# The equality matrix of stage 0's last round set between VectorE's steps of the softmax, and the masks of stage 1 beside it

## The edit

In the last round of stage 0, the cast of the indices and the pieces of the equality matrix leave `dve_slot_step`, the end of the step. `dve_slot_early(g)` stands ahead of the maxima and makes the cast (g = 0) or piece g - 1; `dve_slot_late(g)` stands between the maxima and the inverse of the sums and makes the masks of stage 1 (g = 0) or piece 7 + g (g = 1 to 6). The last step, which has no maxima, makes pieces 6, 7, 14 and 15 after its copy of the turned probabilities. The preparations of stage 2 stay where they were. The products of stage 1 wait once for all 16 pieces.

```diff
+        def dve_masks():
+            dve.wait_ge(loaded["w1"], 16 * 10)
+            dve.tensor_tensor(mask16[:, :, :], row_mask[:, :, :], pair_mask[:, :].unsqueeze(1).to_broadcast([P, B, P]),
+                              ALU.max).then_inc(dve_own, V.up())
+            dve.wait_ge(dve_own, V.now())
+            dve.tensor_scalar(mask16[:, :, :], mask16[:, :, :], NEG, None, ALU.mult).then_inc(aux2_ready.sem, 1)
...
+                fills = last and s == 0 and builds
+                if fills:
+                    dve_slot_early(g)
                 if scored:
                     dve_max(u + c.near, near % 2, 4, c.scale)
+                    if fills:
+                        dve_slot_late(g)
                     dve_recip(u + c.near, near % 2, 4)
+                elif fills:
+                    dve_slot_late(g)
                 dve.wait_ge(out_ready.sem, out_ready.at(u + 1))
...
             if g == 0:
-                dve.wait_ge(loaded["w2"], 16 * 7)
-                dve.tensor_copy(index_f, index_all).then_inc(dve_own, V.up())
                 dve.tensor_copy(index_ownf, index_own).then_inc(dve_own, V.up())
...
-            dve_equal(g)
-            dve_equal(8 + g)
+
+        def dve_slot_early(g):
+            if g == 0:
+                dve.wait_ge(loaded["w2"], 16 * 7)
+                dve.tensor_copy(index_f, index_all).then_inc(dve_own, V.up())
+            else:
+                dve_equal(g - 1)
+            if g == 7:
+                dve_equal(7)
+                dve_equal(14)
+                dve_equal(15)
+
+        def dve_slot_late(g):
+            if g == 0:
+                dve_masks()
+            elif g < 7:
+                dve_equal(7 + g)
...
             pe.wait_ge(atoms_by_dve, slot_weights_ready)
+            pe.wait_ge(equal_ready, CH)
             for i in range(CH):
-                pe.wait_ge(equal_ready, 2 * (i % 8) + 1 + i // 8)
...
-                if s == 1:
-                    dve.wait_ge(loaded["w1"], 16 * 10)
-                    dve.tensor_tensor(mask16[:, :, :], row_mask[:, :, :],
-                                      pair_mask[:, :].unsqueeze(1).to_broadcast([P, B, P]),
-                                      ALU.max).then_inc(dve_own, V.up())
-                    dve.wait_ge(dve_own, V.now())
-                    dve.tensor_scalar(mask16[:, :, :], mask16[:, :, :], NEG, None, ALU.mult).then_inc(aux2_ready.sem, 1)
+                if s == 1 and not builds:
+                    dve_masks()
```

More of the change, by code:

```diff
@@ L579, in step @@
                     dve_stats(b * c.ns, c.ns)
-                if last and s == 0 and builds:
+                if fills:
                     dve_slot_step(g)
```

## The computation

```python
# stage 0: causal attention, 16 heads of width 128, f32
x = x + attn(layernorm(x), W_Q, W_K, W_V, W_O, b_Q, b_K, b_V, b_O)
# stage 1: attention to ctx, 32 heads of width 8; a key is masked by a row mask or a pair mask
x = x + xattn(layernorm(x), ctx, mask_pair, mask_row, Wq, ...)
# stage 2: experts; the weights of 2048 slots go to places mask_idx of a 256 x 256 matrix
deltas   = softmax(expert_atom_weights) @ atoms
weighted = deltas * sigmoid(importance)               # 8 experts x 2048 slots
contrib  = segment_sum((xt[:, mask_idx % 256] * vals).T, mask_idx // 256)
```

## Where the time went without the edit

| | before |
|---|---|
| time, median of 3 runs | 2111.81 us (2102.28 to 2112.59) |
| the profiled execution: time, span | 2109.82 us, 2108.0 us |
| busy over the span: PE, DVE, ACT, POOL | 1904.8, 1109.9, 738.4, 451.0 us |
| chain of work that ended last, by engine | PE 79%, DVE 10%, issue 4%, ACT 4% |
| 150 to 250 us (stage 0, rounds before the last): PE, DVE busy; granted clock | 100.00, 46.53 of 100.00 us; 1.00 |
| 255 to 360.7 us (last round, entry to stage 1): PE, DVE busy; granted clock | 83.61, 63.65 of 105.70 us; 0.89 |

### One profiled run, no edit

How to read it: one execution, slowest core, us unless ns; L and a number is a source line. 1 busy time by engine, 2 the same in 40 slices (tenths; PEclk the granted TensorE clock), 3 DMA queues, 4 the chain that set the end, 5 groups by cost and what they waited for, 6 DMA issues and landing times.

```text
span 2108.0 us, 33550 instructions
## 1 busy us (share of the span) xinstructions
PE 1904.8 (90%) x11343; PEld 1489.6 (71%) x11343; DVE 1109.9 (53%) x2089; ACT 738.4 (35%) x2820; POOL 451.0 (21%) x500
## 2 busy tenths in 40 slices
PE   7999986998989849997999899999989975979998
PEld 6999975555455535556999789889769973656775
DVE  4444556676657656544666544444431128785444
ACT  2222212675047633223555422222223323552222
POOL 0111101422011111112343311111012210112773
PEclk9999989999979979998999999999989996898999
DMA  9000001010020001103000030000045536000333
GB/s 339 8 0 0 0 1 47 2 42 1 0 103 1 2 16 34 41 0 160 1 0 0 2 158 1 0 0 0 9 162 176 185 116 213 1 1 28 102 104 123
DMA packets 40311, 114.82 MB, mean 54 GB/s; under 512 B 8014, under 2 KB 21526, under 8 KB 33942
## 3 DMA queue, kind: packets, MB, share of 16 engines
q1 hardware_dynamic: 32966, 94.90, 12.7%
q0 software_dynamic: 7232, 18.43, 2.7%
HBM read 98.82 MB, written 14.48 MB: 54 GB/s over the span
## 4 chain that ended last, share of the span: by engine, by line
PE 79%; DVE 10%; issue 4%; ACT 4%; DMA 1%; POOL 1%; DVEq 0%; SPq 0%; POOLq 0%; ACTq 0%
PE bank L427 13%; PE bank L485 8%; PE bank L436 6%; PE bank L1407 5%; PE bank L474 5%; PE bank L449 4%; PE bank L1563 4%; PE bank L1576 4%; PE bank L704 4%; PE bank L1345 3%; PE bank L1916 3%; PE bank L1386 3%; PE bank L763 3%; ACT work L890 2%; PE bank L388 2%
## 5 line engine op out<-in xcount | busy, mean ns | idle before, releaser
L381 POOL TENSOR_TENSOR work<-work,small 128x512 f32<-128x512 f32 x98 | 101.9, 1039 | 659.2 <-DVE small L375 659.2
L427 PE MATMUL bank<-work,arena_a 128*128 128x256 f32 x1024 | 235.9, 384 | 2.9 <-issue 2.2
L427 PEld LDWEIGHTS bank<-work,arena_a 128*128 128x128 f32 x1024 | 197.3, 193 | 30.7 <-issue 2.6
L615 ACT ACTIVATE work<-bank 128x512 f32<-128x512 f32 x96 | 57.3, 597 | 422.1 <-PE bank L474 422.1
L890 ACT ACTIVATE work<-bank,small 128x128 f32<-128x128 f32 x512 | 179.7, 382 | 67.6 <-DVE small L715 67.5
L369 ACT ACTIVATE work<-bank,small 128x128 f32<-128x128 f32 x392 | 138.5, 365 | 159.6 <-DVE small L362 159.6
L704 PE MATMUL bank<-ident,work 128*128 128x128 f32 x768 | 111.0, 291 | 25.4 <-ACT work L1013 11.4
L715 DVE TENSOR_REDUCE small<-bank 128x8 f32<-128x1024 f32 (+1 forms) x96 | 117.2, 1222 | 27.4 <-PE bank L763 24.9
L485 PE MATMUL bank<-arena_a,work 128*128 128x256 f32 x512 | 128.0, 394 | 1.4 <-ACT work L615 1.4
L704 PEld LDWEIGHTS bank<-ident,work 128*128 128x128 f32 x768 | 90.7, 149 | 50.3 <-ACT work L1013 23.7
L436 PE MATMUL bank<-arena_a,work 128*128 128x256 f32 x512 | 121.1, 380 | 0.0
(11 more groups left out here) (345 smaller groups left out, 3694.8 us busy)
## 6 DMA issues: line engine op xcount, KB each, us to landing
arena_a<-in_fc SPq DMA_DIRECT2D x23, 1028.0 KB, 4.8
arena_b<-in_fc SPq DMA_DIRECT2D x8, 1024.0 KB, 11.7
arena_a<-pairs SPq DMA_DIRECT2D x24, 256.0 KB, 5.1
arena_a<-in_w13e SPq DMA_DIRECT2D x4, 1408.0 KB
arena_a<-in_codes SPq DMA_DIRECT2D x8, 384.0 KB, 3.0
arena_a<-in_scales SPq DMA_DIRECT2D x8, 384.0 KB, 3.6
arena_b<-in_w2e SPq DMA_DIRECT2D x2, 1408.0 KB
arena_a<-in_wq SPq DMA_DIRECT2D x4, 512.0 KB, 10.1
```

Source lines behind the costliest of these rows:

```text
L381: pool.tensor_tensor(probs, probs, rsum[:, r, 0:nh].unsqueeze(2).to_broadcast([P, nh, w]), ALU.mult).then_inc(probs_ready.sem, 1)
L427: last = pe.matmul(PJ[n][:, j * nt:(j + 1) * nt], w[:, k, h * P:(h + 1) * P], v[:, k, :], start=(k == 0), stop=(k == DC - 1))
```

## Measured

The kernel now needs 0.59% less time.

| | before | after |
|---|---|---|
| time, median of 20 runs each | 2111.32 us (2101.31 to 2116.20) | 2096.80 us (2088.03 to 2104.08) |
| ratio after to before, 95% interval | | 0.9941 (0.9929 to 0.9954) |
| the profiled execution: time, span | 2109.82, 2108.0 us | 2096.26, 2094.5 us |
| busy over the span: PE, DVE, ACT, POOL | 1904.8, 1109.9, 738.4, 451.0 us | 1901.7, 1108.1, 738.4, 449.7 us |
| last round, from the sum of step 0 to the end of TensorE's last output: PE busy, granted clock | 75.00 of 91.40 us, 0.87 | 69.79 of 77.50 us, 0.91 |

By the ratio the change takes away 12.5 us, between 9.7 and 15.0; the medians differ by 14.5 us.

What follows compares the result with a forecast made beforehand. TensorE was taken to set the pace in stage 0, held back by VectorE's pieces in the last round. Gains of 6.6, 1.8, 1.5 and 4.9 us, less 0.4, make 14.4: 2097.5 us, 2089 to 2106 in 8 of 10 cases.

Steps and rivals of the forecast that it cites:

- The whole sum: Last round of stage 0 and border to stage 1: gains of 14.8 us together, less 0.4 us lost, make 14.4 us.
- The waits of the mix: Last round of stage 0: TensorE's mix stops waiting for VectorE's copies, 6.6 us in three steps, about 1.8 in the last.
- The lower clock behind the gaps: Last round of stage 0: matmuls behind the gaps that ran at a lower granted clock, perhaps 1.5 us gained.
- Pieces that make the reciprocals 0.1 to 0.3 us late, 0.4 us lost: VectorE's idle stretches: pieces fit almost exactly, each reciprocal 0.1 to 0.3 us later, costing TensorE 0.4 us.
- The entry to stage 1: Border, output end to the norm's first transpose: norm runs beside the equality matmuls, 9.7 us becomes 4.8, so 4.9 go.
- The strongest way to no gain: Seven steps: pieces slowed beside GpSimd delay maxima and reciprocals over 1 us; about 8 us return, 2105 us; within 0.5%: 0.27.

## Review

### Why the prediction was right, and which of its terms were not

**The main cause is the one foreseen: VectorE's pieces of the equality matrix, and once the cast of the indices, stood ahead of the copies for which TensorE's mix waits, and now they do not.** The mix waited 6.6 us in three steps of the last round; after the change it waits nothing there, and the undisturbed steps take 9.34 or 9.35 us, as a step without pieces does. With the steps' pieces moved alone, and the end of the stage left as it was, the last round up to step 6 took 71.08 us against 80.56, and the kernel 7.0 us less (3.0 to 11.2). With the end alone (the last step's pieces after its copy, the masks early) it took 6.8 us less (2.1 to 11.4).

**The whole sum** of the prediction was 14.4 us, all of it ahead of the first transpose of the next stage's norm. The trace shows 17.1 us there (from the sum of step 0, 101.10 to 84.02), the runs 12.5 us in the time (9.7 to 15.0). So the time came out near the forecast of 2097.5 us, but in part by luck: errors of opposite sign met, and not all of the 17.1 shows in the time. Term by term:

- *The waits of the mix*, 6.6 us in three steps and 1.8 us of the last step's wait: right. They are 0, and 2.65 us became 0.83.
- *The lower clock behind the gaps*, put at "perhaps 1.5 us" without rows behind it: mis-sized; the rows show 4.1 us. Of the kernel before, the scores and output of step 1 took 1.92 and 2.67 us, the mix and output of the last step 2.05 and 3.51 us; after the change they take 1.05, 1.89, 1.13 and 1.99. Filling the same gaps with idle products in the old order, without moving a piece, brought just these four durations and 3.4 us in the two steps. So of the 12.4 us that the seven steps gained (91.40 to 79.02), 3.4 to 4.1 are the clock in these executions, one of each kernel, and the rest mostly the waits. How much of it comes back each time is not shown: with the end moved alone the last step had gaps as short as with the whole change, and yet its clock was 0.50 and its output took 3.78 us.
- *Pieces that make the reciprocals 0.1 to 0.3 us late, 0.4 us lost*: nothing was lost. From maxima to reciprocal it takes 2.46 us with a piece of 1.67 us in between, and took 2.47 without. Two causes fit together: the idle stretches were as long as the pieces, and the pieces that had taken 1.71 us beside GpSimd's multiplication take 1.28 us where GpSimd rests.
- *The entry to stage 1*, 9.7 us to fall to 4.8: mis-sized. From the end of TensorE's last output to the first transpose it is 339.91 to 346.47, 6.56 us. The step that failed is "output ends, then 0.90 us, then the products, 3.9 us, then the transposes": the prediction let the last sum follow the output and did not count that the four pieces of the last step, 5.7 us of VectorE (2.47 + 3.25), end after it. The sum came 1.56 us after the output. With two of the four pieces made in step 3 instead, the last step fell from 8.11 to 6.59 us and the wait of the products from 2.42 to 0.90.

The mis-sized terms have opposite signs: 2.6 us more for the clock, 0.4 for the loss that did not come, 1.7 less (3.2 for 4.9) at the entry, which makes 15.7 of the 17.1. Of the other 1.4 us 0.8 lie in steps 1 and 2: together they gained 5.6 us (24.29 to 18.69), where the wait of the mix in step 1 (3.18) and the slower matmuls behind it (1.65) make 4.8; the term counted only waits of VectorE's copies and not the 0.28 us of "issue" ahead of the mix of step 2, nor that TensorE's groups of matmuls follow each other more closely without a wait. Steps 5 and 6 give 0.5 in the same way: their mixes waited 1.01 and 2.39 us, and the steps fell by 1.26 and 2.62.

**The strongest way to no gain** that was named, pieces that run long beside a busy GpSimd and so make maxima and reciprocals over a microsecond late, did not come about. That late reciprocals cost time is shown: with both pieces of a step, 2.95 us, put into one stretch of 1.57 us, the round took 85.57 us and not 79.02, half of the gain of these steps. By the waits it lost 4.0 us; the rest is slower matmuls at the lower clock, in one execution. It is not enough that the pieces are out of the way of the copies; they have to fit.

**Where the other microseconds went.** From the sum of step 0 to the end the two profiled executions differ by 16.3 us (2108.0 less 259.64, and 2094.5 less 262.45), 17.1 of them won by the first transpose of the norm; after it stage 1 took 1.3 and stage 2 2.6 us longer and stage 3 3.0 us less, each with the stretches at the lower clock in other places but the same work. Ahead of the last round, where both kernels do the same, the profiled execution of after is 2.8 us late, with a stretch at the lower clock that the other has not. That is how 17.1 us became a difference of 13.5 us between two spans. Single executions of one kernel spread over 15 us and more, and the time goes with the granted clock of the whole execution: of 23 of the kernel before, the fastest took 2102.71 us at 0.955, and the three slowest 2119.07 to 2119.60 us at 0.942 to 0.944. At the same 0.950 three executions of the kernel before took 2105.15, 2108.59 and 2110.47 us, two of the kernel after 2094.32 and 2096.26, so a luckier clock alone does not make the gain. The part of the 17.1 that the runs do not show (their interval ends at 15.0) can't be told from chance by these profiles; it stays open whether some of it is given back each time.

### What to carry to other kernels

Where an engine with spare time does extra work in a loop that another engine paces, look in the timeline for the places where it waits for that engine, and put pieces there that are no longer than the wait; the same work at the end of a step stands ahead of the next step's copies. Count the gap and look also for slower matmuls behind it. And look again at the last, shorter step: where four pieces were collected, they became a wait of their own.

### What the runs showed of the hardware

In the two profiled executions the stretches at the lower granted clock lie in other places even in stages that the change does not touch, which took 1.3 and 2.6 us more and 3.0 us less. Whether the shift by some microseconds moved them or chance did is not shown. Either way a kernel's parts are better compared from one of its own landmarks to the next than by its span.

VectorE's TENSOR_SCALAR on 8 elements a partition (L290), 0.17 us in the kernel before, took 1.13 us after the change, when GpSimd's fills (MEMSET, L923) ran beside it, and ended with them (344.67 and 344.63 us); the TENSOR_TENSOR just ahead of it took 0.17 us beside the same fill. In the kernel before, the fills had ended (355.31 us) before it began (358.72). The Trainium skill, page "SBUF — State Buffer", section "Who interferes with whom", says that copy, cast and tensor_scalar can, in modes that use two ports, take the port pair that VectorE shares with GpSimd, and that the one that comes second blocks until the other is done. This trace agrees: 1.13 us beside the fill for 0.17 without it. The norm's rows come after it, and the transposes waited 0.51 us for them.
